# Cross-attention and routed feed-forward on eight cores: another order of the first loads, a query path that carries the deviation separately, and an identity made on the chip

## Chip, cores and metric

The kernel runs on one Trainium2 chip, on 8 of its NeuronCores. Every core gets its own arrays and runs the same program; there is no exchange between cores. The metric is the device time in microseconds (us) of the slowest core.

## What is computed

There are 4 sequences of 256 rows of 128 numbers. Cut to what matters:

```python
def layer(x, ctx, mask):                       # x, ctx: (4, 256, 128); mask: (4, 256, 256)
    n = layernorm(x)                           # over the 128 numbers, no gain
    Q, K, V = heads(n @ w_q.T), heads(ctx @ w_k.T), heads(ctx @ w_v.T)   # 16 heads of 8
    scores = Q @ K.T / sqrt(8)
    scores = where(mask == 0, -1e9, scores)
    x = x + concat(softmax(scores) @ V) @ w_o.T + b_o
    h = layernorm(x)
    s = sigmoid(h @ gate_w.T)                  # 32 experts; 2 of 4 groups, then the best 8, are kept
    w = 2.5 * kept(s + gate_bias, s) / sum
    routed = sum_e w[e] * (silu(h @ expert_gate[e].T) * (h @ expert_up[e].T)) @ expert_down[e].T
    shared = (silu(h @ shared_gate.T) * (h @ shared_up.T)) @ shared_down.T
    return x + routed + shared
```

## The kernel before, in words

**Tiling.** A core takes half of one sequence: 128 query rows (`x_sb`, one row per partition) against all 256 rows of that sequence's context. The 16 heads are worked as 8 units of 2 heads, the units as two batches of 4. A unit's scores are 128 x 512 numbers and fill one PSUM bank: first the mask bias is written there by a product of a bf16 identity `identb` with `bias` (`mask_bias`, L262), then the product of placed queries and keys is added (`batch_scores`, L275). Four heads are worked beside each other on four groups of 32 rows of TensorE. For that `q_placed` holds the transposed queries four times, each time with all rows zero but those of one head of each row group (`place_queries`, L522; the zeros and ones are `place_rows`).

**Start.** The program is written engine by engine, so each engine's order is that of the code. SP's queue loads `x_sb`, `q_in` (identity, places and query weights), `mask_sb`, `v_in` (value, output and router weights), `row_sb` (the two bias rows, spread over the partitions) and three packs of expert weights (L214 to L221). ScalarE's queue loads `k_in` (transposed context and key weights, L454). TensorE first runs 9 products of constants (`keep_awake`, L327), makes the keys (L332), runs 4 more products of constants, and then turns the normalised rows `xn` (L336) and makes the queries (L338). VectorE takes mean and variance of x (L511, L512), adds epsilon (`vareps`, L513), waits until GpSimd has raised it to the power of -0.5 (`rstd`, L235), and makes `xn` (L515) and `identb` (L518). It scales the turned rows (`xnT`, L537) and places the queries in two instructions of two heads. GpSimd makes `bias` from the mask (L238). TensorE writes the mask bias for four units ahead of the scores of the first batch.

**Softmax.** For each unit VectorE takes the negated row maxima straight from PSUM (`row_max`, `minus_top`, L528), ScalarE the exponentials of each head with their sum (L466), TensorE turns them in four 128 x 128 pieces (L289), and VectorE, for two units ScalarE, copies the turned pieces to `probT` (L534). Between the first four maxima and the fifth VectorE also spreads the values into `v_wide` (L549). TensorE sums the values (L316).

**Rest.** Output projection, second layer norm, router, expert products (L402, L410) and the down product (L428) follow, and SP stores the result. Between the softmax and the rest stand `xb` (x plus output bias, L243 on GpSimd, its statistics L578 on VectorE), which needs `row_sb`.

Of the kernel before, what the change touches and what calls it, by code (L numbers as in the profile page):

```python
# [17 lines left out]
ALU = mybir.AluOpType  # L18
# [3 lines left out]
P = 128  # L22
# [42 lines left out]
def build(nc, x, kpack, qpack, vpack, rows, mask, wgT, wuT, wdT, out):  # L65
    with ExitStack() as ctx:
        def sb(name, shape, dt=F32):
            return ctx.enter_context(nc.sbuf_tensor(name, shape, dt))
# [10 lines left out]
        q_in = sb("q_in", [P, QPACK])  # L79
# [7 lines left out]
        ident = q_in[:, ID0:ID0 + P]  # L87
        place_rows = q_in[:, PLACE0:PLACE0 + GH]
        wk, wq = k_in[:, WK0:WK0 + P], q_in[:, WQ0:WQ0 + P]
# [11 lines left out]
        xn, xnT, xb = sb("xn", [P, D]), sb("xnT", [P, P]), sb("xb", [P, D])  # L101
# [34 lines left out]
        d_x, d_k, d_q = sem("loaded_x"), sem("loaded_k"), sem("loaded_q")  # L136
# [3 lines left out]
        pool_set = sem("pool_set")  # L140
        identb_ready, bias_ready, xb_ready = sem("identb_ready"), sem("bias_ready"), sem("xb_ready")
# [3 lines left out]
        xn_ready, xnT_ps, xnT_ready = sem("xn_ready"), sem("xnT_ps"), sem("xnT_ready")  # L145
# [30 lines left out]
        xnT_place, q_place = t_ps[:, 1, 0:P], t_ps[:, 1, P:2 * P]  # L176
# [36 lines left out]
        def _(sp):  # L213
            sp.dma_start(x_sb[:, :], x).then_inc(d_x, 16)  # L214
            sp.dma_start(q_in[:, :], qpack).then_inc(d_q, 16)
            sp.dma_start(mask_sb[:, :], mask).then_inc(d_mask, 16)
            sp.dma_start(v_in[:, :], vpack).then_inc(d_v, 16)
            sp.dma_start(row_sb[:, :], rows.partition_broadcast(P)).then_inc(d_rows, 16)
# [41 lines left out]
        def _(pe):  # L260
            def mask_bias(place, heads):
                nc.tensor.matmul(place, identb[:, :], bias[:, :].unsqueeze(1).broadcast_to([P, heads, S]),  # L262
                                 start=True, stop=False, skip_group_check=True)

            def batch_scores(b, groups):

                if b:
                    pe.wait_ge(q_placed_ready, 2)
                else:
                    pe.wait_ge(kT_ready, 1)  # L270
                    pe.wait_ge(q_placed_ready, 1)
# [75 lines left out]
            pe.wait_ge(q_placed_ready, UH)  # L347
# [152 lines left out]
        def _(dve):  # L500
            chain = [0]

            def link(ins):
# [32 lines left out]
            dve.wait_ge(xnT_ps, 1)  # L536
# [181 lines left out]
```

## Time and profile before

| What | Value |
|---|---|
| Time before, median of 3 runs | 39.38 us (39.18 to 39.40) |
| The profiled execution's own time | 39.21 us |
| Its span on the slowest core (core 6), first to last instruction | 37.3 us |
| Spans of the 8 cores | 36.2 to 37.3 us |
| Share of the span in which each engine is busy | TensorE 89%, VectorE 59%, ScalarE 43%, GpSimd 17% |
| Chain that ended last, by engine | TensorE 65%, VectorE 24%, ScalarE 2% |

The profile is of one execution, and times inside it are counted from the first instruction of the span. Between span and device time lie 1.9 us, which belong to launch and end. Engines are called PE (TensorE), PEld (its weight loads), DVE (VectorE), ACT (ScalarE), POOL (GpSimd) and SP; a name with a q behind it is that engine's instruction queue, where transfers are issued. A row of the timeline gives start, duration, engine, line, operation, what is written from what, and how many; in brackets stands how long the engine had been idle before it and what it waited for. The duration of a single PE row includes the way through the array, so for a sequence the distance of the starts counts. The chain that ended last is followed back from the last instruction, and its rows give start, length, engine, tile, line and count.

### The profile page before, as it was taken

Reading aid. Unit: us, or ns where it says so; the run is one execution under the profiler, and the core shown is the slowest. Engines: PE = TensorE matmul, PEld = TensorE weight load, DVE = VectorE, ACT = ScalarE, POOL = GpSimd, SP = SyncE. Lnnn points to the kernel's source line nnn.
Section 4 is the critical chain, followed back from the end, with each engine's and each line's share of the span. In section 5 each row is a group of like instructions: output and inputs, shape, how many; then the busy total and the mean of one; then the engine's idle time right before and its main releaser. Section 6 shows DMA issues by size and latency. Waiting matters only on the chain.

```text
span 37.3 us, 746 instructions; the slowest of 8 cores (36.2 to 37.3 us)
## 1 busy us (share of the span) xinstructions
PE 33.2 (89%) x273; PEld 23.9 (64%) x273; DVE 22.1 (59%) x70; ACT 16.1 (43%) x50; POOL 6.4 (17%) x15
## 2 busy tenths in 40 slices
PE   1999999959999999999999969999999979999500
PEld 1333152244667557896659749999999959999300
DVE  0006230038099999999997352488885789796300
ACT  0780004000019999999990031795406594000000
POOL 4900504700040000000191006000000019100000
PEclk9999999999999999999999999999999999999999
DMA  0087878878979999998620000001000000000011
GB/s 0 13 263 243 69 123 63 57 79 234 301 289 308 364 308 308 308 345 364 261 83 28 0 0 0 0 0 26 0 0 0 0 0 0 0 0 0 0 40 31
DMA packets 1443, 4.21 MB, mean 113 GB/s; under 512 B 160, under 2 KB 1056, under 8 KB 1056
## 3 DMA queue, kind: packets, MB, share of 16 engines
q1 hardware_dynamic: 1296, 3.97, 39.2%
q10 hardware_dynamic: 144, 0.20, 1.6%
q8 instruction: 2, 0.03, 0.3%
q14 instruction: 1, 0.01, 0.1%
HBM read 4.10 MB, written 0.07 MB: 112 GB/s over the span
## 4 chain that ended last, share of the span: by engine, by line
PE 65%; DVE 24%; ACT 2%; issue 2%
PE s_ps L327 14%; DVE minus_top L528 12%; PE o_ps L428 10%; PE s_ps L410 10%; PE t_ps L402 10%; DVE probT L534 6%; PE o_ps L316 4%; PE t_ps L332 3%; PE s_ps L275 3%; PE s_ps L262 2%; ACT gate L497 2%; PE t_ps L338 1%; PE s_ps L378 1%; PE t_ps L393 1%; DVE v_wide L549 1%
## 5 line engine op out<-in xcount | busy, mean ns | idle before, releaser
L466 ACT ACTIVATE prob<-s_ps,minus_top 128x256 f32<-128x256 f32 x14 | 6.5, 506 | 4.7 <-DVE minus_top L528 4.7
L327 PE MATMUL s_ps<-const-bfloat16-1.0 128*32 128x512 bf16 x13 | 5.4, 582 | 0.8 <-PEq L710 0.8
L528 DVE TENSOR_REDUCE minus_top<-s_ps 128x2 f32<-128x512 f32 x7 | 4.4, 681 | 1.2 <-PE s_ps L275 1.2
L402 PE MATMUL t_ps<-x2T,wg_sb 128*128 128x128 f32 x34 | 4.5, 278 | 0.2 <-ACT gate L497 0.2
L402 PEld LDWEIGHTS t_ps<-x2T,wg_sb 128*128 128x128 f32 x34 | 4.1, 192 | 0.4 <-ACT gate L497 0.4
L327 PEld LDWEIGHTS s_ps<-const-bfloat16-1.0 128*32 128x32 bf16 x13 | 1.6, 133 | 3.8 <-issue 3.8
L428 PE MATMUL o_ps<-wd_sb,hid 128*128 128x128 f32 x34 | 4.0, 276 | 0.0
L410 PE MATMUL s_ps<-x1cT,wu_sb 128*128 128x128 f32 x32 | 3.9, 278 | 0.0
L428 PEld LDWEIGHTS o_ps<-wd_sb,hid 128*128 128x128 f32 x34 | 3.9, 192 | 0.0
L497 ACT ACTIVATE gate<-t_ps 128x512 f32<-128x512 f32 (+2 forms) x6 | 2.7, 472 | 2.6 <-PE t_ps L402 2.6
L410 PEld LDWEIGHTS s_ps<-x1cT,wu_sb 128*128 128x128 f32 x32 | 3.7, 192 | 0.0
L275 PE MATMUL s_ps<-kT,q_placed 32*128 32x256 f32 x28 | 3.4, 401 | 0.0
L466 ACT ACTIVATION_READ_ACCUMULATOR prob<-s_ps,minus_top 128x1 f32 x14 | 3.4, 240 | 0.0
L608 DVE TENSOR_TENSOR hid<-gw_sb,s_ps 128x512 f32<-128x512 f32 (+1 forms) x5 | 2.8, 580 | 0.4 <-POOL gw_sb L257 0.3
L275 PEld LDWEIGHTS s_ps<-kT,q_placed 32*128 32x128 f32 x28 | 2.1, 184 | 1.3 <-issue 1.2
L289 PE MATMUL t_ps<-q_in,prob 128*128 128x128 f32 x16 | 2.6, 285 | 0.0
L616 DVE TENSOR_TENSOR gw_sb<-s_ps,gate 128x512 f32<-128x512 f32 (+1 forms) x4 | 2.2, 554 | 0.6 <-ACT gate L497 0.6
L257 POOL TENSOR_TENSOR gw_sb<-gate,up_sb 128x512 f32<-128x512 f32 x1 | 1.3, 1276 | 7.4 <-ACT gate L497 7.4
L289 PE MATMUL s_ps<-q_in,prob 128*128 128x128 f32 x16 | 2.4, 280 | 0.0
L289 PEld LDWEIGHTS t_ps<-q_in,prob 128*128 128x128 f32 x16 | 1.7, 140 | 1.0 <-DVE v_wide L549 0.4
L316 PE MATMUL o_ps<-probT,v_wide 128*32 128x128 f32 x64 | 2.3, 277 | 0.0
L262 PE MATMUL s_ps<-bias,identb 128*128 128x512 bf16 x7 | 2.2, 379 | 0.0
(106 smaller groups left out, 44.2 us busy)
## 6 DMA issues: line engine op xcount, KB each, us to landing
wg_sb<-in_wgT SPq DMA_DIRECT2D x1, 1088.0 KB, 11.5
wu_sb<-in_wuT SPq DMA_DIRECT2D x1, 1088.0 KB, 14.4
wd_sb<-in_wdT SPq DMA_DIRECT2D x1, 1088.0 KB, 16.5
k_in<-in_kpack ACTq DMA_DIRECT2D x1, 192.0 KB, 2.7
v_in<-in_vpack SPq DMA_DIRECT2D x1, 144.0 KB, 5.1
q_in<-in_qpack SPq DMA_DIRECT2D x1, 130.0 KB, 2.6
mask_sb<-in_mask SPq DMA_DIRECT2D x1, 128.0 KB, 4.5
row_sb<-in_rows SPq DMA_DIRECT2D x1, 80.0 KB, 7.9
```

The lines of the kernel that those rows point to most:

```text
L262: nc.tensor.matmul(place, identb[:, :], bias[:, :].unsqueeze(1).broadcast_to([P, heads, S]), start=True, stop=False, skip_group_check=True)
L275: last = nc.tensor.matmul(s_place(BATCH * b + j, i), q_placed[rows_of, UH * b + i, :], kT[rows_of, :], start=False, stop=True, skip_group_ ...
L289: last = nc.tensor.transpose(t_place(u, i)[:, c, :], prob[:, u, i, c * P:(c + 1) * P], ident)
L316: last = nc.tensor.matmul(o_ps[ROWS * r:ROWS * (r + 1), 0:P], v_wide[:, c, slot * P + ROWS * r:slot * P + ROWS * (r + 1)], probT[:, u, c, ...
L327: nc.tensor.matmul(bank[0:ROWS, :], ones[:, 0:ROWS], ones, start=True, stop=True, skip_group_check=True)
L402: last = nc.tensor.matmul(g_place(k)[:, i * P:(i + 1) * P], wg_sb[:, (first + i) * P:(first + i + 1) * P], x2T[:, :], start=True, stop=True)
L410: last = nc.tensor.matmul(u_place(k)[:, i * P:(i + 1) * P], wu_sb[:, (first + i) * P:(first + i + 1) * P], (x1cT if k else x2T)[:, :], sta ...
L428: last = nc.tensor.matmul(o_ps[:, 0:D], hid[:, k, i * P:(i + 1) * P], wd_sb[:, first + i, :], start=(k == 0), stop=(k == NFG - 1 and i == ...
L466: nc.scalar.activation(prob[:, u, i, :], s_place(u, i), ACT.Exp, bias=minus_top[:, h:h + 1], accum_out=z[:, r, slot:slot + 1]).then_inc(p_ ...
L497: nc.scalar.activation(gate[:, k, 0:count * P], g_place(k), ACT.Silu).then_inc(gate_ready, 1)
L528: nc.vector.tensor_reduce(minus_top[:, UH * u:UH * (u + 1)], s_bank(u).rearrange("q (i k) -> q i k", k=S), AX.X, ALU.max, negate=True).the ...
L608: nc.vector.tensor_tensor(hid[:, k, 0:count * P].rearrange("f (i t) -> f i t", t=P), gw_sb[:, k, 0:count * P].rearrange("f (i t) -> f i t" ...
```

## The change

The identity and the places leave the `q_in` pack: the places, now scaled by 1/sqrt(8), and the query weights go into the `k_in` pack (264 KB where it had 192 KB), and the identity is made on the chip by GpSimd, once in f32 and once in bf16. SP's queue loads x, the K pack, the mask and the expert weights; V pack and rows are issued on ScalarE's queue behind its first activation. VectorE only centres x (`xc`) and does not wait for the deviation. The deviation is turned by a product of its own, copied by ScalarE to `rstdT`, and multiplied in where the queries are placed, now in four instructions. `bias` is made by VectorE. On TensorE the 9 + 4 products of constants become 7, the rows are turned ahead of the key product, and in the first batch only unit 0 has its mask bias ahead of the scores; those of units 1 to 3 are added behind them.

The core of the diff:

```diff
-WARM, FILL_COUNT = 9, 4
+WARM = 7
+BIAS_LATER = (1, 2, 3)
...
+        rstdT_place = o_ps[:, P:2 * P]
...
             sp.dma_start(x_sb[:, :], x).then_inc(d_x, 16)
-            sp.dma_start(q_in[:, :], qpack).then_inc(d_q, 16)
+            sp.dma_start(k_in[:, :], kpack).then_inc(d_k, 16)
             sp.dma_start(mask_sb[:, :], mask).then_inc(d_mask, 16)
-            sp.dma_start(v_in[:, :], vpack).then_inc(d_v, 16)
-            sp.dma_start(row_sb[:, :], rows.partition_broadcast(P)).then_inc(d_rows, 16)
...
+            nc.gpsimd.memset(all_ones[:, :], 1.0).then_inc(ones_set, 1)
             nc.gpsimd.memset(minus_half[:, :], -0.5)
+            pool.wait_ge(ones_set, 1)
+            nc.gpsimd.affine_select(out=ident, in_=all_ones[:, :], pattern=[[-1, P]], compare_op=ALU.is_equal, fill=0.0,
+                                    base=0, channel_multiplier=1).then_inc(ident_set, 1)
+            nc.gpsimd.affine_select(out=identb[:, :], in_=all_ones[:, :], pattern=[[-1, P]], compare_op=ALU.is_equal, fill=0.0,
+                                    base=0, channel_multiplier=1).then_inc(ident_set, 1)
             nc.gpsimd.memset(v_wide[:, :, :], 0.0)
...
-            pool.wait_ge(d_mask, 16)
-            nc.gpsimd.tensor_scalar(bias[:, :], mask_sb[:, :], 0.0, MASKED, ALU.is_equal,
-                                    ALU.mult).then_inc(bias_ready, 1)
...
+                pe.wait_ge(kT_ready, 1)
                 for i in range(UH):
+                    pe.wait_ge(q_placed_ready, UH * b + i + 1)
                     for j in groups:
...
+            pe.wait_ge(ident_set, 2)
+            pe.wait_ge(xc_ready, 1)
+            nc.tensor.transpose(xcT_place, xc[:, :], ident).then_inc(xcT_ps, 1)
             pe.wait_ge(d_k, 16)
             nc.tensor.matmul(k_place, wk, ctxT, start=True, stop=True).then_inc(k_ps, 1)
-            keep_awake(FILL_COUNT, m_ps)
-            pe.wait_ge(d_q, 16)
-            pe.wait_ge(xn_ready, 1)
-            nc.tensor.transpose(xnT_place, xn[:, :], ident).then_inc(xnT_ps, 1)
-            pe.wait_ge(xnT_ready, 1)
-            nc.tensor.matmul(q_place, wq, xnT[:, :], start=True, stop=True).then_inc(q_ps, 1)
-
-            pe.wait_ge(identb_ready, 1)
+            pe.wait_ge(rstd_ready, 1)
+            nc.tensor.transpose(rstdT_place, rstd[:, :].broadcast_to([P, P]), ident).then_inc(rstdT_ps, 1)
+            pe.wait_ge(xcT_ready, 1)
+            nc.tensor.matmul(q_place, wq, xcT[:, :], start=True, stop=True).then_inc(q_ps, 1)
+
             pe.wait_ge(bias_ready, 1)
-            for u in range(BATCH):
-                masked(u)
+            masked(0)
             batch_scores(0, range(BATCH))
+            for u in BIAS_LATER:
+                mask_bias(s_bank(u), UH, later=True).then_inc(s_ready[u], 1)
...
-            act.dma_start(k_in[:, :], kpack).then_inc(d_k, 16)
 
             nc.scalar.activation(tiny[:, :], ones[:, 0:1], ACT.Exp)
-
+            act.dma_start(v_in[:, :], vpack).then_inc(d_v, 16)
+            act.dma_start(row_sb[:, :], rows.partition_broadcast(P)).then_inc(d_rows, 16)
+
+            act.wait_ge(xcT_ps, 1)
+            nc.scalar.activation(xcT[:, :], xcT_place, ACT.Copy).then_inc(xcT_ready, 1)
+            act.wait_ge(rstdT_ps, 1)
+            nc.scalar.activation(rstdT[:, :], rstdT_place, ACT.Copy).then_inc(rstdT_ready, 1)
             act.wait_ge(k_ps, 1)
...
+            nc.vector.tensor_scalar(xc[:, :], x_sb[:, :], mean_var[:, 0:1], None, ALU.subtract).then_inc(xc_ready, 1)
             nc.vector.tensor_scalar(vareps[:, :], mean_var[:, 1:2], EPS, None, ALU.add).then_inc(var_ready, 1)
-            dve.wait_ge(rstd_ready, 1)
-            nc.vector.tensor_scalar(xn[:, :], x_sb[:, :], mean_var[:, 0:1], rstd[:, :],
-                                    ALU.subtract, ALU.mult).then_inc(xn_ready, 1)
-            dve.wait_ge(d_q, 16)
-            nc.vector.tensor_copy(identb[:, :], ident).then_inc(identb_ready, 1)
...
+            dve.wait_ge(d_mask, 16)
+            nc.vector.tensor_scalar(bias[:, :], mask_sb[:, :], 0.0, MASKED, ALU.is_equal, ALU.mult).then_inc(bias_ready, 1)
+
+            def place_queries(t):
+                nc.vector.scalar_tensor_tensor(out=q_placed[:, t, :], in0=q_place, scalar=place_rows[:, t:t + 1], in1=rstdT[:, :],
+                                               op0=ALU.mult, op1=ALU.mult).then_inc(q_placed_ready, 1)
...
-            dve.wait_ge(xnT_ps, 1)
-            nc.vector.tensor_scalar(xnT[:, :], xnT_place, QSCALE, None, ALU.mult).then_inc(xnT_ready, 1)
+            dve.wait_ge(rstdT_ready, 1)
             dve.wait_ge(q_ps, 1)
-            place_queries(0)
-            place_queries(1)
+            for t in range(GH):
+                place_queries(t)
```

TensorE at the start of the program, before (`s_ps` are the score banks, `t_ps` the banks of keys and queries; the row with the constant is `keep_awake`):

```order
L327 MATMUL s_ps<-const-bfloat16-1.0 32x512 x9
L332 MATMUL t_ps<-k_in 128x256
L327 MATMUL s_ps<-const-bfloat16-1.0 32x512 x4
L336 MATMUL t_ps<-q_in,xn 128x128
L338 MATMUL t_ps<-xnT,q_in 128x128
L262 MATMUL s_ps<-bias,identb 128x512 x4
L275 MATMUL s_ps<-kT,q_placed 128x256 x8
L349 MATMUL t_ps<-v_in,k_in 128x128 x2
```

The same place after the change:

```order
L328 MATMUL s_ps<-const-bfloat16-1.0 32x512 x7
L334 MATMUL t_ps<-ident,xc 128x128
L336 MATMUL t_ps<-k_in 128x256
L338 MATMUL o_ps<-ident,rstd 128x128
L340 MATMUL t_ps<-xcT,k_in 128x128
L265 MATMUL s_ps<-bias,identb 128x512
L275 MATMUL s_ps<-kT,q_placed 128x256 x8
L265 MATMUL s_ps<-bias,identb 128x512 x3
L351 MATMUL t_ps<-v_in,k_in 128x128 x2
```

The turn of x moved ahead of the key product, a turn of the deviation came in between keys and queries, the four fills are gone, and three of the four mask products moved behind the scores.

VectorE at the start of the program, before:

```order
L511 BN_STATS stats<-x_sb 128x6
L512 BN_AGGR mean_var<-stats 128x2
L513 TENSOR_SCALAR vareps<-mean_var 128x1
L515 TENSOR_SCALAR xn<-x_sb,mean_var,rstd 128x128
L518 CAST identb<-q_in 128x128
L537 TENSOR_SCALAR xnT<-t_ps 128x128
L522 TENSOR_TENSOR q_placed<-t_ps,q_in 128x256 x2
L528 TENSOR_REDUCE minus_top<-s_ps 128x2 x4
```

and after the change:

```order
L518 BN_STATS stats<-x_sb 128x6
L519 BN_AGGR mean_var<-stats 128x2
L520 TENSOR_SCALAR xc<-x_sb,mean_var 128x128
L521 TENSOR_SCALAR vareps<-mean_var 128x1
L523 TENSOR_SCALAR bias<-mask_sb 128x256
L526 SCALAR_TENSOR_TENSOR q_placed<-t_ps,k_in,rstdT 128x128 x4
L531 TENSOR_REDUCE minus_top<-s_ps 128x2 x4
```

The centring stands ahead of `vareps`, the mask's conversion stands ahead of the placing, and the copy of the turned rows and the identity's conversion left VectorE.

## Rows read from the trace of the kernel before

**Rows 1.** Spans and granted clock of all cores: core, span, clock.

```profile
core 3: 37.1 us, clock 1.000
...
core 6: 37.3 us, clock 1.000
core 7: 36.2 us, clock 1.000
```

**Rows 2.** The chain that ended last on core 6: start, us, what.

```profile
0.76 4.00 PE s_ps L327 x9
...
5.92 1.31 PE s_ps L327 x4
...
8.36 0.86 PE s_ps L262 x4
9.22 1.07 PE s_ps L275 x13
...
22.84 0.97 PE s_ps L410 x8
```

**Rows 3.** Timeline of core 6, start to 19 us, SP's queue, VectorE, GpSimd and TensorE.

```profile
1.14 0.43 SPq L215 DMA_DIRECT2D q_in<-in_qpack  x1
...
2.08 0.43 SPq L217 DMA_DIRECT2D v_in<-in_vpack  x1
...
3.04 0.29 DVE L511 BATCH_NORM_STATS2 stats<-x_sb 128x6 f32<-128x128 f32 x1 [3.04 <-DMA x_sb<-in_x]
...
3.89 0.55 POOL L235 TENSOR_TENSOR rstd<-vareps,minus_half 128x1 f32<-128x1 f32 x1 [2.06 <-DVE vareps L513]
...
4.47 0.35 DVE L515 TENSOR_SCALAR xn<-x_sb,mean_var,rstd 128x128 f32<-128x128 f32 x1 [0.73 <-POOL rstd L235]
...
6.15 1.09 POOL L238 TENSOR_SCALAR bias<-mask_sb 128x256 bf16<-128x256 int32 x1 [1.72 <-DMA mask_sb<-in_mask]
...
8.39 0.76 DVE L522 TENSOR_TENSOR q_placed<-t_ps,q_in 128x256 f32<-128x256 f32 x2 [0.58 <-PE t_ps L338]
...
10.22 0.71 PE L349 MATMUL t_ps<-v_in,k_in 128*128 128x128 f32 x4
10.31 2.48 DVE L528 TENSOR_REDUCE minus_top<-s_ps 128x2 f32<-128x512 f32 x4 [1.16 <-PE s_ps L275]
10.55 0.45 POOL L243 TENSOR_TENSOR xb<-x_sb,row_sb 128x128 f32<-128x128 f32 x1 [3.31 <-DMA row_sb<-in_rows]
...
11.30 0.48 PE L275 MATMUL s_ps<-kT,q_placed 32*128 32x256 f32 x1
...
13.11 0.68 DVE L528 TENSOR_REDUCE minus_top<-s_ps 128x2 f32<-128x512 f32 x1
...
17.30 0.28 DVE L578 BATCH_NORM_STATS2 xb_stats<-xb 128x6 f32<-128x128 f32 x1
```

**Rows 4.** Timeline of core 3, mask bias and first row maximum.

```profile
6.75 1.09 POOL L238 TENSOR_SCALAR bias<-mask_sb 128x256 bf16<-128x256 int32 x1 [1.49 <-DMA mask_sb<-in_mask]
...
10.10 0.69 DVE L528 TENSOR_REDUCE minus_top<-s_ps 128x2 f32<-128x512 f32 x1 [1.99 <-PE s_ps L275]
```

**Rows 5.** Timeline of core 7, 4.8 to 9.5 us.

```profile
4.88 1.04 PE L327 MATMUL s_ps<-const-bfloat16-1.0 128*32 128x512 bf16 x4
...
5.34 0.53 DVE L515 TENSOR_SCALAR xn<-x_sb,mean_var,rstd 128x128 f32<-128x128 f32 x1 [0.73 <-POOL rstd L235]
5.39 1.09 POOL L238 TENSOR_SCALAR bias<-mask_sb 128x256 bf16<-128x256 int32 x1
...
9.14 0.69 DVE L528 TENSOR_REDUCE minus_top<-s_ps 128x2 f32<-128x512 f32 x1 [1.16 <-PE s_ps L275]
```

**Rows 6.** Transfers of core 6: what, queue, KB, us from issue to landing.

```profile
wu_sb<-in_wuT SPq DMA_DIRECT2D x1, 1088.0 KB, 14.4
...
v_in<-in_vpack SPq DMA_DIRECT2D x1, 144.0 KB, 5.1
q_in<-in_qpack SPq DMA_DIRECT2D x1, 130.0 KB, 2.6
```

More of the change, by code:

```diff
@@ L51 @@
 TAKEN = 3.0e38
-WARM, FILL_COUNT = 9, 4
-CTX0, WK0, KPACK = 0, S, S + P
-ID0, PLACE0, WQ0, QPACK = 0, P, P + GH, P + GH + P
+WARM = 7
+BIAS_LATER = (1, 2, 3)
+CTX0, WK0, WQ0, PLACE0, KPACK = 0, S, S + P, S + 2 * P, S + 2 * P + GH
 WV0, WO0, GW0, VPACK = 0, P, 2 * P, 2 * P + E
@@ L62, in head_at, with build @@
     return GH * (u % BATCH) + UH * (u // BATCH) + i
-def build(nc, x, kpack, qpack, vpack, rows, mask, wgT, wuT, wdT, out):
+def build(nc, x, kpack, vpack, rows, mask, wgT, wuT, wdT, out):
     with ExitStack() as ctx:
@@ L78, in build @@
         k_in = sb("k_in", [P, KPACK])
-        q_in = sb("q_in", [P, QPACK])
         v_in = sb("v_in", [P, VPACK])
@@ L86, in build @@
         ctxT = k_in[:, CTX0:CTX0 + S]
-        ident = q_in[:, ID0:ID0 + P]
-        place_rows = q_in[:, PLACE0:PLACE0 + GH]
-        wk, wq = k_in[:, WK0:WK0 + P], q_in[:, WQ0:WQ0 + P]
+        place_rows = k_in[:, PLACE0:PLACE0 + GH]
+        wk, wq = k_in[:, WK0:WK0 + P], k_in[:, WQ0:WQ0 + P]
         wv, wo, gw = v_in[:, WV0:WV0 + P], v_in[:, WO0:WO0 + P], v_in[:, GW0:GW0 + E]
@@ L100, in build @@
         rstd = sb("rstd", [P, 1])
-        xn, xnT, xb = sb("xn", [P, D]), sb("xnT", [P, P]), sb("xb", [P, D])
+        xc, xcT, xb = sb("xc", [P, D]), sb("xcT", [P, P]), sb("xb", [P, D])
+        all_ones, ident_sb = sb("all_ones", [P, P]), sb("ident", [P, P])
+        rstdT = sb("rstdT", [P, P])
+        ident = ident_sb[:, :]
         kT = sb("kT", [P, S])
@@ L134, in build @@
         m_ps = s_ps[:, S_RING - 1, :]
-        d_x, d_k, d_q = sem("loaded_x"), sem("loaded_k"), sem("loaded_q")
+        d_x, d_k = sem("loaded_x"), sem("loaded_k")
         d_v = sem("loaded_v")
@@ L139, in build @@
         d_wg, d_wu, d_wd = sem("loaded_wg"), sem("loaded_wu"), sem("loaded_wd")
-        pool_set = sem("pool_set")
-        identb_ready, bias_ready, xb_ready = sem("identb_ready"), sem("bias_ready"), sem("xb_ready")
+        ones_set, ident_set, pool_set = sem("ones_set"), sem("ident_set"), sem("pool_set")
+        bias_ready, xb_ready = sem("bias_ready"), sem("xb_ready")
         dve_step = sem("dve_step")
@@ L144, in build @@
         var_ready, rstd_ready = sem("var_ready"), sem("rstd_ready")
-        xn_ready, xnT_ps, xnT_ready = sem("xn_ready"), sem("xnT_ps"), sem("xnT_ready")
+        xc_ready, xcT_ps, xcT_ready = sem("xc_ready"), sem("xcT_ps"), sem("xcT_ready")
+        rstdT_ps, rstdT_ready = sem("rstdT_ps"), sem("rstdT_ready")
         k_ps, kT_ready = sem("k_ps"), sem("kT_ready")
@@ L175, in build @@
         zT_place = s_ps[:, 0, 0:P]
-        xnT_place, q_place = t_ps[:, 1, 0:P], t_ps[:, 1, P:2 * P]
+        xcT_place, q_place = t_ps[:, 1, 0:P], t_ps[:, 1, P:2 * P]
+        rstdT_place = o_ps[:, P:2 * P]
         x1cT_place, logit_place = t_ps[:, 0, 0:P], t_ps[:, 1, 0:E]
@@ L260, in _, with mask_bias @@
         def _(pe):
-            def mask_bias(place, heads):
-                nc.tensor.matmul(place, identb[:, :], bias[:, :].unsqueeze(1).broadcast_to([P, heads, S]),
-                                 start=True, stop=False, skip_group_check=True)
+            def mask_bias(place, heads, later=False):
+                return nc.tensor.matmul(place, identb[:, :], bias[:, :].unsqueeze(1).broadcast_to([P, heads, S]),
+                                        start=not later, stop=later, skip_group_check=True)
             def batch_scores(b, groups):
[L267 to L271, printed above, removed]
+                pe.wait_ge(kT_ready, 1)
                 for i in range(UH):
+                    pe.wait_ge(q_placed_ready, UH * b + i + 1)
                     for j in groups:
@@ L275, in batch_scores @@
                         last = nc.tensor.matmul(s_place(BATCH * b + j, i), q_placed[rows_of, UH * b + i, :], kT[rows_of, :],
-                                                start=False, stop=True, skip_group_check=True)
-                        if i == UH - 1:
+                                                start=(i == 0 and BATCH * b + j in BIAS_LATER),
+                                                stop=(BATCH * b + j not in BIAS_LATER), skip_group_check=True)
+                        if i == UH - 1 and BATCH * b + j not in BIAS_LATER:
                             last.then_inc(s_ready[j], 1)
@@ L690 @@
     place_of_row = np.arange(P) % ROWS // DK
-    places = (place_of_row[:, None] == np.arange(GH)[None, :]).astype(np.float32)
+    places = QSCALE * (place_of_row[:, None] == np.arange(GH)[None, :]).astype(np.float32)
     shared = {
-        "qpack": np.concatenate([np.eye(P, dtype=np.float32), places, a["L0_xattn_w_q"].T], 1),
         "vpack": np.concatenate([values, out_rows, a["L0_ffn_gate_w"].T], 1),
@@ L705 @@
             "x": a["x"][b, q],
-            "kpack": np.concatenate([a["ctx_1024"][b].T, a["L0_xattn_w_k"].T], 1),
+            "kpack": np.concatenate([a["ctx_1024"][b].T, a["L0_xattn_w_k"].T, a["L0_xattn_w_q"].T, places], 1),
             "mask": a["mask_BxSxS2_ik0"][b, q],
@@ L710 @@
     nc = bacc.Bacc("TRN2", target_bir_lowering=False, num_devices=1)
-    names = ("x", "kpack", "qpack", "vpack", "rows", "mask", "wgT", "wuT", "wdT")
+    names = ("x", "kpack", "vpack", "rows", "mask", "wgT", "wuT", "wdT")
     args = [nc.dram_tensor(f"in_{n}", maps[0][f"in_{n}"].shape, mybir.dt.from_np(maps[0][f"in_{n}"].dtype),
```

7 lines of the change are left out of this document (1 added, 6 removed).

## Prediction

> **What bounds the kernel now.** I read the spans of the cores first, then the chain that ended last, then the timeline of its first stretch on several cores, then the transfers. In the spans the reader is to see three cores between 36.2 and 37.3 us [rows 1]. The first row maximum starts at 10.31 us on core 6, 10.10 on core 3 and 9.14 on core 7 [rows 3 to 5]. Subtracting gives 27.0, 27.0 and 27.1 us. So everything behind the first row maximum takes the same 27.0 us on each core, and the cores differ only in when they get there. The time is the latest first row maximum + 27.0 us + the 1.9 us between span and device time.
>
> What ends last ahead of that maximum differs by core. On core 6 it is TensorE: constants, keys, constants, the turned rows and the queries, four mask products, then the scores [rows 2]. On core 3 it is the mask: GpSimd waited for it until 6.75 us, and the maximum came 3.35 us after [rows 4].
>
> TensorE's clock matters too. The granted clock is listed as 1.000 [rows 1], but nine products of 512 columns took 4.00 us, 0.44 each, which is the pace of the 1.2 GHz level, and four took 0.86, 0.215 each, the pace of 2.4 GHz [rows 2]. Core 7 ran its four fills in 1.04 us with the last one's way through the array, at the upper level from the start; on core 6 the same four still took 1.31 us, 5.92 to 7.23 [rows 2, 5]. So core 6, the slowest, got its upper level only during the fills, though the engine had hardly paused since 0.76.
>
> **The change, part by part.** I follow core 6, then core 3.
>
> x is still first on SP's queue. Core 6 had it at 3.04 [rows 3]. It no longer shares the wires with a K pack of another queue; I take a gain of 0, bounds 0 and 0.4.
>
> Statistics to the start of the power take 0.85 us (3.04 to 3.89). The centring is put ahead of `vareps`; the nearest row is `xn`, 0.35 us long, so the power starts 0.27 later, at 4.16, and ends at 4.71 [rows 3]. `xc` is ready near 3.95. Two warm products less free TensorE at 0.76 + 7 x 0.44 = 3.87 [rows 2], so the turn of x runs at about 3.95 and its copy on ScalarE ends by 4.6.
>
> The K pack takes the place of `q_in`, which landed 2.6 us after its issue at 1.14, so at 3.74 [rows 3, 6]; with 264 KB for 130, but without 192 KB beside it, I take 4.0, bounds 3.7 and 4.6. The key product then ends at 5.2 at the lower level (it lay between 4.76 and 5.92 on core 6 [rows 2]), the turned deviation is in PSUM at 5.5 and ScalarE's copy at 5.85 (0.3 and 0.35, estimates from four 128-column products in 0.71 and `xn`'s 0.35 [rows 3]), and the queries at about 5.9. Before, queries were there when the placing started at 8.39 [rows 3]: 2.5 us earlier. A core with late x, such as core 7, whose `xn` started 0.87 us after core 6's [rows 3, 5], has them at 6.7.
>
> The mask now counts. VectorE converts it. No row shows that instruction on VectorE; the lower bound is 0.38 us, one of two placings of 256 columns in 0.76, the upper bound GpSimd's own 1.09 [rows 3]. I take 0.38, since the engine and the size are those of the placing. It stands ahead of the placing on VectorE's queue: if the mask lands late, placing, scores and the first maximum wait behind it. Four placings of 128 columns follow; bounds 0.19 (half of 0.38) and 0.35; I take 0.27, so the first query head is there 0.65 us after the mask. From the first score to the first maximum it was 1.16 us (9.15, which is 8.39 + 0.76, to 10.31); the second head's placing is done within that. The four mask products, 0.86 us on the path before, leave one, beside the placing; the other three stand behind the scores, each beside a row maximum of 0.60 (2.48 for four).
>
> Core 6: mask at 6.15, scores at 6.80, maximum at 7.96. Core 3: mask at 6.75, scores 7.40, maximum at 8.56. Core 7: mask by 5.39, queries 6.7, maximum at 8.1. The mask stays third on SP's queue with 58 KB less ahead of it, worth 0 to 0.2, taken as 0. Core 3 becomes the slowest: 8.56 + 27.0 + 1.9 = 37.5 us.
>
> I add 0.2 for collisions. GpSimd now clears 1088 columns while VectorE centres and has two more instructions of its own. On core 7 `xn` took 0.53 beside GpSimd's `bias`, on core 6 0.35 without it [rows 3, 5].
>
> Identity: two selections of 128 columns on GpSimd are in no row. Lower bound 0.45 (`xb`, 128 columns), upper bound 1.09 (`bias`, 256 columns) [rows 3]. At the upper bound the identity is ready near 3.1 and the clearing behind it near 4.2, just when the power wants the engine. Cost 0, hidden by the wait for x; past the upper bound it delays the deviation one for one.
>
> Sum against the profiled 39.21: core 6's 10.31 becomes the slowest core's 8.56, -1.75; collisions +0.2; 37.7. The median of the runs is 39.38, 0.17 above that execution, so I say 37.8.
>
> **What is late next.** The fifth maximum started 2.80 us after the first (13.11), and on core 3 will want to at 11.4. It needs unit 4's scores, whose product started 1.08 us after the value product (10.22, 11.30), and 1.0 more for both heads. So the V pack must have landed by 9.3. Before it landed at 2.08 + 5.1 = 7.2 [rows 3, 6]. The rows landed at 10.55 and are wanted 0.5 us ahead of 17.30 - 1.5, at 15.3. The up weights landed near 18 (third behind V in steps of 0.47, + 14.4) and are wanted at 22.84 - 1.5 = 21.3 [rows 2, 3, 6].
>
> **Rivals.**
>
> *B, the clock comes late.* Seven products instead of thirteen, then single ones with waits between. If a core like core 6 has no rise before its scores, the first batch takes 1.07 us more [rows 2] and two mask products 0.22 each more: 7.96 becomes about 9.3, and 9.3 + 27.0 + 1.9 + 0.2 = 38.4. For it speaks that core 6 rose only after 5.9 us of nearly unbroken products; against it that core 7 was up by 4.9. The Trainium skill, TensorE: Matmul & The Clock Gate, says under What's actually happening that the throttled clock is the default and activity releases it. By that rule, taking activity away costs, and the sum is 38.4 where one core goes without; by core 7's row seven products were enough there, and it stays 37.8.
>
> *C, the values or rows come late.* V and rows now stand on another queue than the gate weights, which SP issues one place behind the mask instead of three. If weights and V take turns, V lands between 7.2 and, with a pack of 1088 KB beside its 144, several us later. At 10.0 the cost is 0.7 us: 38.5. Rows at 16 would cost the same.
>
> *D, slower.* The same mechanism at its full size, in one place, `v_in`. Fifth maximum before: 13.11. It starts V's landing + 2.1, so from a landing of 11.0 nothing is left of the gain, and at 11.6 the time is 39.8. For it speaks that up weights needed 14.4 us from issue; against it that V is issued near its old time, since ScalarE's queue has no K pack ahead of it, and that its first packets are out before the weights' first. The Trainium skill, DMA: Bandwidth & Descriptors, under Queues, rings and completion order, says that each engine takes turns between queues packet by packet. By that rule alone V would end not long before the gate weights, which gives this rival's time; by the row of V before, 7.2, it costs nothing.
>
> *E, the identity is late.* At 2.0 us for each selection the clearing ends at 5.9, the power at 6.5, and the first maximum is still near 8.6; at 2.5 each it is at 9.6 on every core: 38.7. Then the change would not take the deviation off the path.
>
> **How the numbers follow.** Forecast as worked out, with landings moved by some tenths either way: 0.47, 37.2 to 38.4. Mask and x earlier than now, below 37.2: 0.07. B 0.16, C 0.17, D 0.07, E 0.06. The range leaves out the lowest case and D with the tails of B and C: 37.2 to 39.2. A measurement of this kernel tells about 1% from no change, 0.4 us, so faster means below 39.0. From the forecast, the lowest case, E and most of B and C: 0.82. Within 1%: tails of B and C and a part of D, 0.10. Slower: 0.08.
>
> **What would show it.** First row maximum at 7.9 to 8.7 us on all cores, and 27.0 us behind it; VectorE waiting for the mask ahead of `bias`; `bias` 0.35 to 0.45 us. B shows in products of 512 columns at 0.43 us beyond 6 us. C and D show in TensorE waiting for `v_in` ahead of the value product or VectorE for `xb`, and in more than 27.0 us behind the first maximum. I am wrong in the main step if the mask was not the later of the two paths, or if the stretch behind the first maximum grows.

## The result and the profile after

The changed kernel takes 43.85 us (median of 4 runs, 43.33 to 44.27) against 39.34 before: ratio 1.104, interval 1.094 to 1.113. It is 4.5 us slower, where 37.8 was forecast. (Ratios leave out runs in which one die ran disturbed; medians are of all runs.)

The profiled execution took 43.33 us. First its cores, which answer to [rows 1]:

```profile
core 0: 41.3 us, clock 0.917
...
core 3: 38.8 us, clock 1.000
...
core 6: 41.5 us, clock 1.000
core 7: 39.7 us, clock 0.914
```

Beside [rows 1], core 3 is longer by 1.7 us, core 7 by 3.5 and core 6 by 4.2, and some now list a lowered clock. The chain that ended last on core 6, beside [rows 2]:

```profile
0.79 0.38 SPq L217
...
1.22 0.43 SPq L218
...
1.70 8.33 DMA mask_sb<-in_mask
...
10.05 0.30 DVE bias L523
...
10.40 0.61 PE s_ps L265
11.01 2.02 PE s_ps L275 x16
13.03 1.39 PE s_ps L265 x3
14.42 0.85 PE t_ps L351 x4
```

A fifth of the span is now one transfer, the mask's. Behind it the score products that took 1.07 us [rows 2] take 2.02 (16 products in both kernels; [rows 2] count 13), and the mask products 0.46 each where they took 0.215: both are the pace of the 1.2 GHz level. The timeline of core 6 shows why the mask was late, beside [rows 3]:

```profile
0.79 1.28 ACT L457 ACT_TABLE_LOAD   x1 [0.79 <-PEq L711]
...
0.85 0.39 ACTq L458 DMA_DIRECT2D v_in<-in_vpack  x1
...
1.22 0.43 SPq L218 DMA_DIRECT2D k_in<-in_kpack  x1
1.27 0.46 ACTq L459 DMA_DIRECT2D row_sb<-in_rows  x1
...
1.70 0.42 SPq L219 DMA_DIRECT2D mask_sb<-in_mask  x1
...
2.08 0.20 ACT L457 ACTIVATE tiny<-const-bfloat16-1.0 128x1 f32<-128x1 bf16 x1
...
3.30 0.29 DVE L520 TENSOR_SCALAR xc<-x_sb,mean_var 128x128 f32<-128x128 f32 x1
...
3.91 0.47 PE L334 MATMUL t_ps<-ident,xc 128*128 128x128 f32 x1
...
7.23 1.22 PE L336 MATMUL t_ps<-k_in 128*128 128x256 f32 x2 [2.85 <-DMA k_in<-in_kpack]
...
9.25 0.45 POOL L246 TENSOR_TENSOR xb<-x_sb,row_sb 128x128 f32<-128x128 f32 x1 [4.89 <-DMA row_sb<-in_rows]
10.05 0.29 DVE L523 TENSOR_SCALAR bias<-mask_sb 128x256 bf16<-128x256 int32 x1 [6.40 <-DMA mask_sb<-in_mask]
...
13.05 2.48 DVE L531 TENSOR_REDUCE minus_top<-s_ps 128x2 f32<-128x512 f32 x4 [1.67 <-PE s_ps L275]
...
17.13 0.69 DVE L531 TENSOR_REDUCE minus_top<-s_ps 128x2 f32<-128x512 f32 x1 [1.20 <-PE s_ps L275]
```

The reader is to see two things. V is issued on ScalarE's queue at 0.85 us and the rows at 1.27, though both stand in the program behind an activation that runs only at 2.08. V is thus ahead of the K pack, and the rows ahead of the mask. And TensorE, done with seven constants near 3.9, has one short product until 7.23.

The transfers of core 6, beside [rows 6]:

```profile
k_in<-in_kpack SPq DMA_DIRECT2D x1, 258.0 KB, 6.0
v_in<-in_vpack ACTq DMA_DIRECT2D x1, 144.0 KB, 3.3
mask_sb<-in_mask SPq DMA_DIRECT2D x1, 128.0 KB, 8.3
row_sb<-in_rows ACTq DMA_DIRECT2D x1, 80.0 KB, 7.9
```

V, which nobody needs before 9 us, lands at 4.2; K lands at 7.2 and the mask at 10.0. (The K pack is 258 KB in the profile's count, in which the other packs have 192, 144 and 130; the 264 of the text ahead of the result is in units of 1000 bytes.)

The account of core 6: the first maximum moved from 10.31 to 13.05, 2.74 us. Behind it are 41.5 - 13.05 = 28.45 us instead of 27.0, 1.46 more; 1.28 of that lies between the first and the fifth maximum (4.08 instead of 2.80), at the lower clock. Together 4.2 us of span, the whole difference.

### The profile page after: what moved, and what is told of

It is laid out like the page before. It is cut to its first block, busy times and chain, and to the rows that moved or that the text cites. A ratio compares the mean times of both kernels' runs of the same rounds, so it can differ in the third digit from the quotient of the medians.

```text
span 41.5 us, 743 instructions; the slowest of 8 cores (38.7 to 41.5 us)
## 1 busy us (share of the span) xinstructions
PE 33.5 (81%) x268; PEld 25.1 (60%) x268; DVE 22.3 (54%) x71; ACT 16.9 (41%) x52; POOL 6.0 (15%) x17
## 4 chain that ended last, share of the span: by engine, by line
PE 58%; DMA 20%; DVE 10%; ACT 2%; SPq 2%; issue 1%
DMA mask_sb<-in_mask 20%; PE s_ps L275 10%; PE o_ps L430 9%; PE s_ps L412 9%; PE t_ps L404 9%; PE s_ps L265 7%; PE o_ps L317 4%; DVE minus_top L531 3%; DVE probT L537 3%; PE t_ps L290 2%; PE t_ps L351 2%; ACT gate L504 1%; SPq L218 1%; PE s_ps L380 1%; PE t_ps L395 1%
## 5 line engine op out<-in xcount | busy, mean ns | idle before, releaser
L265 PE MATMUL s_ps<-bias,identb 128*128 128x512 bf16 x7 | 3.5, 554 | 1.3 <-DVE bias L523 1.3
L275 PE MATMUL s_ps<-kT,q_placed 32*128 32x256 f32 x28 | 4.3, 554 | 0.0
L328 PE MATMUL s_ps<-const-bfloat16-1.0 128*32 128x512 bf16 x7 | 3.1, 625 | 0.8 <-PEq L711 0.8
L275 PEld LDWEIGHTS s_ps<-kT,q_placed 32*128 32x128 f32 x28 | 2.6, 261 | 1.7 <-issue 1.5
L336 PE MATMUL t_ps<-k_in 128*128 128x256 f32 x2 | 1.2, 715 | 2.8 <-DMA k_in<-in_kpack 2.8
L473 ACT ACTIVATION_READ_ACCUMULATOR prob<-s_ps,minus_top 128x1 f32 x14 | 2.9, 209 | 0.0
L290 PE MATMUL t_ps<-ident,prob 128*128 128x128 f32 x16 | 2.5, 280 | 0.0
L249 POOL TENSOR_SCALAR xb_centred<-xb,xb_mean_var 128x128 f32<-128x128 f32 x1 | 0.6, 609 | 13.0 <-DVE xb_mean_var L584 13.0
L336 PEld LDWEIGHTS t_ps<-k_in 128*128 128x128 f32 x2 | 0.5, 313 | 3.1 <-DMA k_in<-in_kpack 3.1
```

Source lines behind the costliest of these rows:

```text
L265: return nc.tensor.matmul(place, identb[:, :], bias[:, :].unsqueeze(1).broadcast_to([P, heads, S]), start=not later, stop=later, skip_grou ...
L290: last = nc.tensor.transpose(t_place(u, i)[:, c, :], prob[:, u, i, c * P:(c + 1) * P], ident)
L328: nc.tensor.matmul(bank[0:ROWS, :], ones[:, 0:ROWS], ones, start=True, stop=True, skip_group_check=True)
L473: nc.scalar.activation(prob[:, u, i, :], s_place(u, i), ACT.Exp, bias=minus_top[:, h:h + 1], accum_out=z[:, r, slot:slot + 1]).then_inc(p_ ...
```

## The experiments

The kernel before was measured anew beside every run: 39.96 us beside e1 to e4, 39.51 beside e5 to e8, 39.41 beside e9 to e12. Ratios are to these. Differences of some tenths between runs of different groups are therefore not effects.

**1. V and rows back on SP (e1).**

```diff
             sp.dma_start(mask_sb[:, :], mask).then_inc(d_mask, 16)
+            sp.dma_start(v_in[:, :], vpack).then_inc(d_v, 16)
+            sp.dma_start(row_sb[:, :], rows.partition_broadcast(P)).then_inc(d_rows, 16)
...
-            act.dma_start(v_in[:, :], vpack).then_inc(d_v, 16)
-            act.dma_start(row_sb[:, :], rows.partition_broadcast(P)).then_inc(d_rows, 16)
```

> The changed kernel with V pack and rows issued on SP's queue behind the mask, as before the change; all else of the change stays. Theory Q (V and rows on ScalarE's queue, issued at 0.85 and 1.27 us, went ahead of the K pack and the mask): K lands by 4.5 us and the mask by 7.0 on the slowest core, first row maximum at 8.0 to 9.0 on all cores, time 37.5 to 38.8. Rival S (the K pack is late because it is second on SP's queue, whatever stands on the other): K still lands after 6, first maximum after 10.5, time above 41.

Measured: 38.38 to 41.11 us in ten runs, median 39.79; ratio to before 0.982 (0.971 to 0.993). The profiled execution was the longest of the ten. Two of its cores, first core 0:

```profile
4.66 0.70 PE L338 MATMUL t_ps<-k_in 128*128 128x256 f32 x2 [0.40 <-DMA k_in<-in_kpack]
...
6.23 0.29 DVE L523 TENSOR_SCALAR bias<-mask_sb 128x256 bf16<-128x256 int32 x1 [2.69 <-DMA mask_sb<-in_mask]
...
6.93 1.15 PE L277 MATMUL s_ps<-kT,q_placed 32*128 32x256 f32 x16
...
8.06 2.48 DVE L531 TENSOR_REDUCE minus_top<-s_ps 128x2 f32<-128x512 f32 x4 [0.51 <-PE s_ps L277]
```

and core 1:

```profile
6.65 1.22 PE L338 MATMUL t_ps<-k_in 128*128 128x256 f32 x2 [2.02 <-DMA k_in<-in_kpack]
...
9.14 2.09 PE L277 MATMUL s_ps<-kT,q_placed 32*128 32x256 f32 x16 [0.20 <-DVE q_placed L526]
...
11.22 2.49 DVE L531 TENSOR_REDUCE minus_top<-s_ps 128x2 f32<-128x512 f32 x4 [1.45 <-PE s_ps L277]
```

Core 0 does what the prediction said of a core: maximum at 8.06, span 35.2 us, 27.1 behind it. Core 1 has late keys and the lower clock, and a span of 39.4. The mask is used at 5.8 to 7.1 on all cores instead of 7.5 to 10.6. So the transfers ahead of K and mask were the larger cause, and rival S falls: only on core 1 did K come after 6. But the expectation missed in three places: K was used at 4.0 to 6.7 and not by 4.5, the first maximum came at 8.1 to 11.2 and not by 9.0 on all cores, and the median lies 1.0 us above its band. Six of the eight cores had the lower clock in all or most of their scores, which left a second cause.

**2. Only the rows moved, behind the gate weights (e2).**

```diff
             sp.dma_start(wg_sb[:, :], wgT).then_inc(d_wg, 16)
+            sp.dma_start(row_sb[:, :], rows.partition_broadcast(P)).then_inc(d_rows, 16)
...
-            act.dma_start(row_sb[:, :], rows.partition_broadcast(P)).then_inc(d_rows, 16)
```

> The changed kernel with only the rows (80 KB, the same 640 bytes read for every partition) moved to SP's queue behind the gate weights; V stays on ScalarE's queue. If the rows are what fills the transfer engines between 4 and 9 us: K lands near 5 and the mask near 6, first maximum near 9, time 38 to 39.5. If V ahead of K is what counts, or the wires are slow in that stretch for any transfer: K lands as late as in the changed kernel (6.5 to 7.5), time 41.5 or more.

Measured: 40.56 us (40.22 to 41.24), ratio 1.028 (1.009 to 1.046). Transfers of its slowest core:

```profile
k_in<-in_kpack SPq DMA_DIRECT2D x1, 258.0 KB, 5.0
v_in<-in_vpack ACTq DMA_DIRECT2D x1, 144.0 KB, 2.4
mask_sb<-in_mask SPq DMA_DIRECT2D x1, 128.0 KB, 4.9
```

The mask lands 3.4 us sooner after its issue than in the changed kernel (8.3). The time fell by 3.3 us, though not into the band of 38 to 39.5: V was still ahead of K (used at 5.3 to 6.2), and no core ran all its scores at the upper level.

The trace also shows what the rows do. Cores 1, 2, 4 and 6 moved 24 to 67 GB/s between 9 and 11 us, and the rows landed there at 13.1 to 13.8; the other four moved 312 to 343 GB/s and had the rows by 11.8. In the changed kernel core 6 moved 66 to 147 GB/s from 4 to 8 us. So the long slow stretch went where the rows went.

**3. Only V moved, behind the mask (e12).** The complement of the last one: the V line goes to SP behind the mask, the rows stay on ScalarE's queue.

> The changed kernel with only V moved back to SP behind the mask; the rows stay on ScalarE's queue, issued near 0.9 us. With rows alone moved the time was 40.6, with both moved 39.8 (38.4 to 39.4 in its best runs). If the rows are the larger part: mask still after 8 us on the even cores, time 41.5 to 43.5. If V is the larger part: 39 to 40.5.

Measured: 43.14 us (42.83 to 43.71), ratio 1.095 (1.088 to 1.102).

```profile
k_in<-in_kpack SPq DMA_DIRECT2D x1, 258.0 KB, 7.7
...
mask_sb<-in_mask SPq DMA_DIRECT2D x1, 128.0 KB, 8.0
row_sb<-in_rows ACTq DMA_DIRECT2D x1, 80.0 KB, 6.2
```

K and mask are as late as ever (mask used at 7.8 to 10.0), in this execution on odd cores too. The rows, 80 KB, are worth 3.3 us where they stand first. V moved alone gives 0.7 at most: the ratios, 1.088 to 1.102 here and 1.094 to 1.113 for the changed kernel, overlap.

**4. The rows stored 128 times (e8).** It tells bytes from places.

```diff
-            act.dma_start(row_sb[:, :], rows.partition_broadcast(P)).then_inc(d_rows, 16)
+            act.dma_start(row_sb[:, :], rows).then_inc(d_rows, 16)
...
-        "rows": np.concatenate([a["L0_xattn_b_o"], a["L0_ffn_gate_bias"]]),
+        "rows": np.tile(np.concatenate([a["L0_xattn_b_o"], a["L0_ffn_gate_bias"]]), (P, 1)),
```

> The changed kernel with the rows stored 128 times in memory, so that the transfer of the same 80 KB reads 128 different places instead of one; the place on ScalarE's queue stays. If reading one place over and over is what makes the rows slow (160 to 210 ns a piece on cores 0 and 6, 68 to 82 on 3 and 7): rows land by 5.5, mask by 7 on all cores, time 39 to 41. If bytes and number of pieces are what counts: time 43.3 to 44.3, as in the changed kernel.

Measured: 41.03 us (40.15 to 41.62). On core 0 the rows were used at 5.99 us and the mask at 6.39, where the changed kernel had them at 9.69 and 10.46; over all cores the rows were used at 5.8 to 7.2 and the mask at 6.0 to 7.6, both a little later than expected. The queue, the place in it and the 80 KB are unchanged, and so is the number of packets on ScalarE's queue, 288; but on core 0 these (V's and the rows') took 2.6% of the engines' time where they had taken 5.5%. 2.8 us came back. So it is the reading of one place for 128 partitions that is dear, not the bytes or their number of pieces.

**5. The queue move alone, on the kernel before (e4).**

```diff
-            sp.dma_start(v_in[:, :], vpack).then_inc(d_v, 16)
-            sp.dma_start(row_sb[:, :], rows.partition_broadcast(P)).then_inc(d_rows, 16)
...
             nc.scalar.activation(tiny[:, :], ones[:, 0:1], ACT.Exp)
+            act.dma_start(v_in[:, :], vpack).then_inc(d_v, 16)
+            act.dma_start(row_sb[:, :], rows.partition_broadcast(P)).then_inc(d_rows, 16)
```

> The kernel before with V pack and rows moved from SP's to ScalarE's queue behind the K pack and the first activation. Theory Q: V and rows are issued near 1.3 and 1.7 us instead of 2.1 and 2.6 and share the engines with identity, queries and mask; the mask lands 1 to 3 us later than before (8 to 9 us on the slowest core), first maximum 11.3 to 13, time 40.3 to 42. If the queue of V and rows does not matter: 39.2 to 39.6.

Measured: 43.92 us (42.04 to 44.73), more than the 40.3 to 42 expected. V was issued at 1.22 us and the rows at 1.63. Core 3, beside [rows 4]:

```profile
9.82 1.09 POOL L236 TENSOR_SCALAR bias<-mask_sb 128x256 bf16<-128x256 int32 x1 [5.02 <-DMA mask_sb<-in_mask]
...
12.85 2.09 PE L273 MATMUL s_ps<-kT,q_placed 32*128 32x256 f32 x16
...
14.96 2.48 DVE L528 TENSOR_REDUCE minus_top<-s_ps 128x2 f32<-128x512 f32 x4 [7.17 <-PE s_ps L273]
```

The mask came 3.1 us later than in [rows 4], and the wait for it let the clock fall as well: the scores run at the lower pace though this kernel has all thirteen constants. The same happened on cores 4 and 7, with the mask used at 9.6 to 10.0. Core 1 had it at 9.05 and kept the upper level; on the other four it came at 6.2 to 7.1 and cost little. So the one edit, with the arithmetic of before, is enough to make the kernel 2.1 to 4.8 us slower, though its runs are too spread to say that it equals the changed kernel.

**6. V and rows on ScalarE's queue, but behind K's landing (e7).**

```diff
+            act.wait_ge(d_k, 16)
             act.dma_start(v_in[:, :], vpack).then_inc(d_v, 16)
```

> The changed kernel, V and rows still on ScalarE's queue, but ScalarE waits for the K pack before it issues them. Theory Q (what counts is that they are issued before K and mask, not on which queue they stand): K by 4.5, first maximum of cores with the upper clock at 8 to 8.8, of cores with the lower at 9 to 11, time 38.4 to 40, unless V then comes later than 9.5 and holds up the fifth maximum. If a second queue beside SP's is bad at any time: mask after 8, time above 41.

Measured: 49.98 us (49.26 to 50.37). The chain of its slowest core:

```profile
1.21 4.99 DMA k_in<-in_kpack
...
6.21 9.95 DMA v_in<-in_vpack
```

K and mask were fine (mask used at 6.0 to 7.1, first maximum at 8.2 to 10.8), but 144 KB then took 9.95 us beside the weights: V was used at 14.7 to 16.3, TensorE had nothing to do, and the stretch behind the first maximum grew to 34.3 to 37.5 us. The case that the expectation only named as an exception is what happened. This is the predicted rival D at more than its full size, in a place where I had made it. The Trainium skill, DMA: Bandwidth & Descriptors, Queues, rings and completion order, has the engines take turns between queues packet by packet. The prediction read from it that V would end not long before the gate weights. On this core V ended at 16.2 us, the gate weights at 10.8 and the up weights at 15.1, so that reading gives V more than 5 us too early here.

**7. The clock alone: constants added (e3), constants taken away (e11).** e3 is the changed kernel with these two lines:

```diff
             nc.tensor.transpose(xcT_place, xc[:, :], ident).then_inc(xcT_ps, 1)
+            keep_awake(8, m_ps)
...
             nc.tensor.matmul(q_place, wq, xcT[:, :], start=True, stop=True).then_inc(q_ps, 1)
+            keep_awake(4, m_ps)
```

> The changed kernel with 8 products of constants behind the turn of x and 4 behind the queries. Theory Q with the clock as second part: the first maximum of the slowest core hardly moves for the loads (13.0 before, here 12.0 to 12.6, since the first scores take 1.1 instead of 2.0 us), the stretch behind it falls from 28.4 to 27.0 us, time 41.3 to 42.3. If the lower clock cost nothing, 43.3 to 44.3 as in the changed kernel.

Measured: 42.86 us (42.52 to 43.38), ratio 1.089 (1.068 to 1.109): 1.0 us came back, less than the 41.3 to 42.3 expected, and the intervals of the two ratios overlap. On seven cores the scores took 1.15 us instead of 2.09 and 27.1 us lay behind the first maximum; core 4 had a lowered clock and 28.7. That the scores run at the upper level again is thus plainly shown, the price in time less so. Part of the gain was given away by the constants: on core 2 K had landed at 6.5, but the key product ran at 8.77, behind them. e11 is the kernel before with the same constants taken away:

```diff
-WARM, FILL_COUNT = 9, 4
+WARM, FILL_COUNT = 7, 0
```

> The kernel before with 7 constants ahead of the keys and none behind them, all else as before. It prices the removed constants alone. Theory of the clock: several cores reach the upper level only after the scores began, first scores take 2.1 instead of 1.15 us there, slowest core 39.8 to 41.5 us in all. If the constants only cost time on the path: 38.8 to 39.3.

Measured: 41.32 us (40.91 to 41.57), ratio 1.040 (1.032 to 1.048). Core 6:

```profile
3.84 1.22 PE L332 MATMUL t_ps<-k_in 128*128 128x256 f32 x2
6.44 1.09 POOL L238 TENSOR_SCALAR bias<-mask_sb 128x256 bf16<-128x256 int32 x1 [1.71 <-DMA mask_sb<-in_mask]
...
9.47 2.09 PE L275 MATMUL s_ps<-kT,q_placed 32*128 32x256 f32 x16
```

Six of its eight cores have the 2.09. So the six constants that look like waste are worth 1.9 us in the kernel before.

**8. Both causes mended, the rest of the change kept (e5), and two other arrangements (e6, e9, e10).** e5 is e1 with 4 constants behind the turn of x and 3 behind the queries.

> V and rows back on SP behind the mask, and 4 products of constants behind the turn of x and 3 behind the queries; all else of the change stays. Theory (two causes: transfers ahead of K and mask, and the clock): every core is at the upper level when the scores begin, first maximum 8.0 to 9.0, 27.1 behind it, time 37.2 to 38.2. Rival (seven more products delay the keys as much as the clock gives back): 38.4 to 39.4, as without them.

Measured: 38.43 us (38.29 to 38.53), ratio 0.976 (0.971 to 0.981). First maximum 8.75 to 9.47, all scores in 1.15 us, 27.0 to 27.2 behind. It is 0.2 us above the expected band and at the lower edge of the rival's; on cores 0, 4 and 5 the key product ran 0.7 to 1.5 us after K's landing, behind the four constants. Against e1, whose best run took 38.38, the constants bring little in a good execution; what they end is the spread up to 41.11. e6 puts K first on ScalarE's queue:

```diff
-            sp.dma_start(k_in[:, :], kpack).then_inc(d_k, 16)
...
+            act.dma_start(k_in[:, :], kpack).then_inc(d_k, 16)
             nc.scalar.activation(tiny[:, :], ones[:, 0:1], ACT.Exp)
```

> As the run with V and rows back on SP and seven products more, but the K pack goes first on ScalarE's queue, ahead of its first activation, as before the change; SP then issues x, mask, V, rows, weights. The mask becomes second on SP. If the place on the queue decides: K by 4.0 us, mask by 5.5, first maximum near 7.5, 36.8 to 37.6. If K beside x only delays x and the mask is slow whatever its place: within 0.3 us of the kernel with K on SP.

Measured: 40.54 us (40.27 to 40.71), ratio 1.028 (1.022 to 1.034), against both expectations. The mask was in time at last (used at 4.4 to 6.0), but x came at 3.5 to 4.3, and everything of TensorE, the four constants included, stood behind the turn of x. The two slowest cores, 5 and 7, also ran the key product at the lower level (1.22 us, 0.70 on the others) and began their scores 1.4 us or more after the rest. Core 7's TensorE:

```profile
4.46 0.45 PE L335 MATMUL t_ps<-ident,xc 128*128 128x128 f32 x1 [0.49 <-DVE xc L522]
4.84 1.89 PE L329 MATMUL s_ps<-const-bfloat16-1.0 128*32 128x512 bf16 x4
6.66 1.22 PE L338 MATMUL t_ps<-k_in 128*128 128x256 f32 x2
```

K had landed at 4.1, long before 6.66. That names the mend. e9 runs the key product first, with no constant between:

```diff
-WARM = 7
+WARM = 9
...
+            pe.wait_ge(d_k, 16)
+            nc.tensor.matmul(k_place, wk, ctxT, start=True, stop=True).then_inc(k_ps, 1)
             pe.wait_ge(ident_set, 2)
             pe.wait_ge(xc_ready, 1)
...
             nc.tensor.matmul(q_place, wq, xcT[:, :], start=True, stop=True).then_inc(q_ps, 1)
+            keep_awake(1, m_ps)
```

with K on ScalarE's queue, V and rows on SP behind the mask, and ScalarE's copy of the keys moved ahead of the other two.

> The arithmetic of the change, with other loads and another order on TensorE: K pack first on ScalarE's queue; SP issues x, mask, V, rows, weights; TensorE runs 9 constants, the key product as soon as K is there, then the turns of x and of the deviation, the queries, and one constant. Theory (queries no longer wait behind seven fills, engine hardly pauses until the scores): first maximum 7.9 to 8.7 on cores with the upper clock, time 37.0 to 37.9. Rival (x lands 0.7 us later beside the K pack and some cores still stay low): slowest core's first maximum above 9.5, time 38.4 to 40.

Measured: 37.91 us (37.78 to 39.43), ratio 0.961 (0.956 to 0.966), faster than both kernels. Its slowest core:

```profile
5.03 1.22 PE L334 MATMUL t_ps<-k_in 128*128 128x256 f32 x2 [0.20 <-DMA k_in<-in_kpack]
...
5.63 0.28 DVE L524 TENSOR_SCALAR bias<-mask_sb 128x256 bf16<-128x256 int32 x1
...
8.01 1.15 PE L276 MATMUL s_ps<-kT,q_placed 32*128 32x256 f32 x16
...
9.14 2.48 DVE L532 TENSOR_REDUCE minus_top<-s_ps 128x2 f32<-128x512 f32 x4 [0.51 <-PE s_ps L276]
```

The mask is no longer waited for (no bracket behind `bias`). e10 stores the rows 128 times as well:

> As the kernel with K first, with the rows stored 128 times in memory. The rows stand behind V there, where nothing that ends last waits for them, so: within 0.3 us of it, rows landing 2 to 4 us earlier on the even cores. If the reads of one place also slow the pieces of x, K or mask: faster by 0.5 us or more.

Measured: 37.81 us (37.72 to 39.48), ratio 0.960 (0.956 to 0.965), the same as e9. The rows landed 4.9 to 6.5 us after their issue over the cores, 6.1 to 8.7 in e9; on the even cores that is 0.3 to 3.6 us earlier, not the 2 to 4 expected. The best kernel is either of the two.

## Why the prediction was wrong

**What held.** The 27.0 us behind the first maximum (up to 27.2) were seen on every core whose scores ran at the upper clock and whose values were in time. VectorE did wait for the mask ahead of `bias` (6.40 us on core 6), and that path ended last there, as forecast. The arithmetic of the change does what it says: `bias` took 0.29 us on VectorE (0.38 taken), each selection of the identity 0.29 us on GpSimd (bounds 0.45 and 1.09), and x was turned at 3.91 (3.95 taken). On a core with the loads in time the first maximum was at 8.06 (e1).

**The step that failed first** is the sentence under rival D that V is issued near its old time, because no K pack is ahead of it on ScalarE's queue. It was issued at 0.85, not 2.08. I had let the activation and its table load hold the queue; the rows of the kernel before do not show that. e4 shows the price of the queue move by itself, since that edit alone makes 43.92 of the kernel before. No run issues V and rows on ScalarE's queue at 2.08, so how much of this is the early issue and how much the second queue is not shown.

**The term it spoiled.** The mask "stays third on SP's queue with 58 KB less ahead of it, worth 0 to 0.2, taken as 0". The 58 KB are the packs of both queues (130 + 192 - 264), but V and rows were left out. With them, in the profile's units, 258 + 144 + 80 - 130 - 192 = 160 KB more were issued ahead of the mask. It was converted at 10.05 us on core 6 and not at 6.15, so the term taken as 0 was 3.9 us, and 13.05 stands where the sum had a first maximum of 7.96. K was given bounds of 3.7 to 4.6 and was used at 5.6 to 7.6. None of the rivals has this mechanism. The weight of the rows was not seen at all: V alone moved back gives 0.7 us at most, the rows alone 3.3, and e8 shows that 2.8 hang on reading one place 128 times. In the rows of before this could be suspected: 80 KB needed until 10.55 [rows 3]. I read that as lateness of a transfer that stands last, without asking what it did to those beside it. The kernel before has the same slow stretch (core 6: 52 to 111 GB/s from 4 to 8 us), but its K had landed by then, at 3.4, and its mask landed in the middle of it, at 6.1.

**The second cause** was priced and given too little chance. Rival B has the right mechanism and place. Its size was put at 1.3 us on one core; core 6 lost 0.95 us in the scores and 1.46 behind the first maximum, and all eight cores had the slow scores. It was not independent of the loads: in e4, with all thirteen constants, the three cores whose mask came after 9.5 us ran their scores in 2.09 and the five others in 1.15. e3 gives back about 1.0 us in the changed kernel, e11 takes 1.9 from the kernel before, and e5 shows both causes mended together, 38.43, just above the band that the prediction gave to the change as worked out (37.2 to 38.4). The sum of the single parts is not exact, as the largest wait decides each time.

**Rivals C and D** looked for the cost at V being late. In the changed kernel V landed first of all but x, so neither happened. e7 then showed that D's mechanism is real, and larger than I had written.

**What stays open.** The rate of transfers drops on all cores near 4 us and returns 1 to 5 us later. The rows' reads lengthen it, but e8 and e2 still have about 1 us of it (26 to 169 GB/s between 4 and 5 us on all cores of e2). What starts it was not settled. Nor was which cores it holds longest: the mask was latest on cores 0, 2, 4 and 6 in the changed kernel's profile, on 1, 3, 4 and 7 in e4's and on 1, 2, 5 and 6 in e12's.

## What to carry to other kernels

Before a transfer is moved to another queue, write down when it will be issued there and add up the bytes ahead of each urgent transfer over all queues, for a place behind an activation in the program is not a place behind it in time. A small broadcast load belongs behind the urgent ones, or stored spread out; behind V, in e9 and e10, spreading it brought nothing (37.91 and 37.81). Products of constants that keep TensorE's clock up have to be planned anew when the loads they bridge move, and they must not stand between a landing and the product that waits for it.

## What the runs showed of the hardware that I had not expected

- ScalarE's queue issued a transfer at 0.85 us that stood behind an activation whose table load ran from 0.79 to 2.07. The Trainium skill, DMA: Bandwidth & Descriptors, Issuing engines are not separate DMA queues, says that transfers of all queues run on the same engines and interleave; e4, where nothing but the queue of two transfers changed, agrees, with the mask 3.1 us later on core 3.
- The same 640 bytes read for 128 partitions: the kernel takes 43.85 us with this load ahead of the mask, 40.56 with it moved behind the gate weights, and 41.03 with it ahead but stored spread out. So 3.3 us of cost become about 0.5.
- The clock fell back in mid-program. These are stretches of core 0 of the changed kernel (start and end, length, busy times and counts, then granted clock, transfer share, GB/s):

```profile
3.40:6.80 3.40, 0.94 (x3) 0.18 (x1) 0.82 (x4) 0.28 (x1) 0.56 (x1) 1.00 0.92 89
6.80:10.20 3.40, 1.03 (x5) 0.74 (x5) 0.00 (x0) 0.55 (x2) 0.45 (x1) 0.70 0.86 230
10.20:13.60 3.40, 2.79 (x18) 1.45 (x19) 1.48 (x6) 0.00 (x0) 0.00 (x0) 0.50 0.98 320
```

TensorE was busy for 0.94 and 1.03 us in the first two, and the granted clock went to 0.50, the 1.2 GHz level, before the scores. Core 6 lists 1.00 throughout and yet ran its scores at 0.50's pace, and the column has 1.00 for its first 3.4 us too, though its seven constants took 3.15 us, 0.45 each: a level that was low from the start does not stand in that column, and the distance of products of 512 columns (0.43 or 0.215 us) is the surer sign.
